# The attribute load of a graph kernel's first layer, described in elements of 768 bytes

### What is the reference?

```python
def _gatv2(x, Wl, bl, Wr, br, att, bias, src, dst, heads, outc, concat):
    xl = (x @ Wl + bl).reshape(n, heads, outc)
    e_feat = leaky_relu(xl[src] + (x @ Wr + br).reshape(n, heads, outc)[dst], 0.2)
    logits = einsum('ehc,hc->eh', e_feat, att)
    m = segment_max(logits, dst); a = exp(logits - m[dst])
    a = a / segment_sum(a, dst)[dst]
    return segment_sum(xl[src] * a[:, :, None], dst) + bias
...
h = relu(ln(gatv2(x, ...1))); h = relu(ln(gatv2(h, ...2))); h = relu(ln(gatv2(h, ...3)))
x = layernorm(x + h)
...
sums = segment_sum(edge_attr, dst)          # [206250, 96] -> [6250, 96]
e_aggr = sums / maximum(cnt, 1)
h = concat([x, e_aggr, u[batch]]) @ W1 + b1  # batch norm over the nodes, relu, @ W2 + b2
x = layernorm(x + h)
```

### Which lines change?

The load's source and destination are each 9984 contiguous bytes per partition, 128 partitions. The change limits the last dimension of the descriptors to 2 x 96 x 4 = 768 bytes, so that each partition's stretch is described as 13 elements. Bytes, addresses, place in the program and semaphores stay.

```diff
             def load_attributes(k, q):
                 ch = sp.value_load(tab[0:1, bass.ds(2 * k, 1)], min_val=0, max_val=N_CHUNKS - 1)
                 sp.dma_start(ea[:, q, :, :].rearrange("p t f -> p (t f)"),
-                             edge_attr[bass.ds(ch, 1), :, :].rearrange("a p n -> (a p) n")).then_inc(ea_loaded[q], 16)
+                             edge_attr[bass.ds(ch, 1), :, :].rearrange("a p n -> (a p) n"), max_dma_last_dim=2 * D_EDGE * 4).then_inc(ea_loaded[q], 16)
```

### What did one profiled run look like?

One profiled execution on the slowest core, in us unless ns is written; L12 is line 12 of the kernel. 1 busy time (PEld: TensorE's weight loads), 2 busy tenths in 40 slices (PEclk: granted clock), 3 DMA queues, 4 the chain that ended last, 5 costly groups with the idle time before them and its releaser, 6 DMA issues.

```text
span 8030.0 us, 110754 instructions
## 1 busy us (share of the span) xinstructions
PE 5206.1 (65%) x25454; PEld 4303.8 (54%) x25454; DVE 5191.8 (65%) x16258; ACT 4323.3 (54%) x10701; POOL 4769.5 (59%) x4843
## 2 busy tenths in 40 slices
PE   5777777777777656666666666655665665665556
PEld 2666666666666645555555555544554554554444
DVE  3666666666666667777777776756666666666666
ACT  2555555555555455555555555545555555555546
POOL 1656666566656466666666666656666666666640
PEclk7787877777778766776766666766677667667666
DMA  4333333333333222222222222222222222222221
GB/s 125 82 91 90 88 85 91 90 88 85 91 90 86 73 56 59 60 59 59 59 60 58 59 60 59 61 47 55 54 55 54 54 54 55 55 55 55 54 51 48
DMA packets 416364, 543.36 MB, mean 68 GB/s; under 512 B 136173, under 2 KB 325155, under 8 KB 408365
## 3 DMA queue, kind: packets, MB, share of 16 engines
q0 software_dynamic: 154752, 327.15, 18.2%
q1 hardware_dynamic: 261549, 215.52, 9.4%
HBM read 483.66 MB, written 58.58 MB: 68 GB/s over the span
## 4 chain that ended last, share of the span: by engine, by line
DMA 39%; POOL 29%; issue 26%; PE 2%; DVE 2%; POOLq 1%; ACT 1%; SPq 0%; DVEq 0%; ACTq 0%
DMA xl_g<-xl_tab,edges 39%; POOL xl_g L703 29%; PE PS L871 1%; PE PS L731 1%; PE PS L799 0%; POOLq L698 0%; DVE ea L1161 0%; POOLq L701 0%; DMA ea<-state 0%; PE PS L730 0%; ACT msg L1035 0%; DMA digit_tab<-S 0%; POOLq L693 0%; PE PS L869 0%; PE PS L790 0%
## 5 line engine op out<-in xcount | busy, mean ns | idle before, releaser
L703 POOL DMA_INDIRECT xl_g<-xl_tab,edges x4836 | 4768.7, 986 | 2997.8 <-issue 2259.0
L799 PE MATMUL PS<-msg,S 128*128 128x137 f32 x9672 | 1863.4, 362 | 1193.5 <-DVE msg L1319 1192.8
L799 PEld LDWEIGHTS PS<-msg,S 128*128 128x128 f32 x9672 | 1701.9, 259 | 1357.2 <-issue 1141.8
L1220 DVE TENSOR_TENSOR z<-PS,xl_g 128x528 f32<-128x528 f32 x1302 | 865.2, 665 | 2238.1 <-DMA xl_g<-xl_tab,edges 2215.8
L771 PE MATMUL PS<-xr_w,ST 128*128 128x132 f32 x9672 | 1854.7, 350 | 53.6 <-DVE z L1220 42.6
L955 ACT ACTIVATE distT<-PS,neg_node 128x512 f32<-128x512 f32 x1302 | 842.8, 647 | 1859.7 <-PE PS L761 1858.3
L771 PEld LDWEIGHTS PS<-xr_w,ST 128*128 128x128 f32 x9672 | 1696.4, 257 | 167.3 <-issue 97.4
L932 ACT ACTIVATE dist<-node_row,neg_dst 128x128 f32<-128x128 f32 x4836 | 1534.4, 386 | 0.0
L761 PE MATMUL PS<-digits,digit_w 2*128 2x512 bf16 x1302 | 585.5, 450 | 736.4 <-ACT distT L955 652.4
L1227 DVE SCALAR_TENSOR_TENSOR am<-z,att_relu 128x512 f32<-128x512 f32 x1302 | 854.3, 656 | 6.5
L935 ACT ACTIVATE S<-dist 128x512 f32<-128x512 f32 x1302 | 780.4, 599 | 41.1
(11 more groups left out here) (227 smaller groups left out, 3895.4 us busy)
## 6 DMA issues: line engine op xcount, KB each, us to landing
xl_g<-xl_tab,edges POOLq DMA_INDIRECT x4836, 2.5
ea<-edge_attr SPq DMA_DIRECT2D x62, 1248.0 KB, 6.7
xr_w<-xr_tab SPq DMA_DIRECT2D x186, 66.0 KB
dst_r<-dst_rows SPq DMA_DIRECT2D x186, 64.0 KB
node_row<-node_id SPq DMA_DIRECT2D x186, 64.0 KB
state<-t_new SPq DMA_DIRECT2D x126, 68.0 KB
st_old<-state SPq DMA_DIRECT2D x124, 68.0 KB
state<-st_new SPq DMA_DIRECT2D x124, 68.0 KB
```

Of the source, the lines that this page charges most:

```text
L703: pool.indirect_dma_start(xl_g[:, q, t, :], None, xl_tab[stage][:, :], bass.IndirectOffsetOnAxis(idx[:, q, t:t + 1], 0))\
L799: last = pe.matmul(agg_ps, S[:, q, t, :], msg[:, t, :], start=t == 0, stop=t == TILES - 1)
L1220: dve.tensor_tensor(out=z[:, (q + g) % 2, 0:n, :], in0=zp[(q + g) % 2][:, 0:n, :], in1=xl_g[:, q, a:a + n, :], op=ALU.add).then_inc(z_done ...
```

### How long did it take before?

| | |
|---|---|
| median of 3 runs | 8038.11 us (8028.0 to 8052.52) |
| profiled execution, time and span | 8031.81 us, 8030.0 us |
| busy: PE, DVE, ACT, POOL | 65%, 65%, 54%, 59% |
| software queue (gathers): packets, MB, share of 16 engines | 154752, 327.15, 18.2% |
| hardware queue (all else): packets, MB, share of 16 engines | 261549, 215.52, 9.4% |
| packets under 8 KB, of all | 408365 of 416364 |

### Did it help?

About level: a run takes 0.32% more time than it did.

The changed kernel takes 8068.9 us (median of 13 runs, 8052.3 to 8083.4) against 8042.44 us before (13 runs, 8025.86 to 8053.41): ratio 1.0032, 95% interval 1.0024 to 1.0041. It became slower by about 26 us, where 136 us of gain were forecast. The profiled execution's span is 8064.7 us.

A forecast was written before the change was run, and what follows sets the result against it. The prediction took GpSimd's gathers to bound the kernel. It took 62 x 2.2 = 136 us off 8038 for 7902 us, 8 times in 10 between 7850 and 7990; 8 us allowed for a longer load cost nothing.

The forecast's parts named there:

- That gathers bound the kernel: Whole kernel: GpSimd's gathers, their landing, execution and the gap between them, make up 94% of the span.
- 3.1 us of excess per item: First layer: the gather issued right behind the attribute load holds the chain 5.65 us in the mean, usually 2.5 us.
- 2.5 us off the gathers per microsecond: First layer against second, which lacks this load: 42.3 against 39.8 us per item, from 369 and 392 gathers in 600 us.
- 0.5 us per whole-row element: Attribute load: 128 elements of 9984 bytes are eight per DMA engine, each taking some 0.5 us.
- That the queues take turns by element: DMA engines: with 768 byte elements a gather's row waits a thirteenth as much; its excess drops from 3.1 to perhaps 0.7 us.
- gain of 2.2 us per item: First layer: the held gather's smaller excess saves 2.2 us per item (between 1.5 and 2.7), 136 us over 62 items.
- The other side: First layer: engines serve the load ahead of the gather; smaller elements add 1 us per item, 8100 us; slower by over 0.3%: 0.07.

### Why was the prediction wrong?

**The main cause.** The change made the load slower to serve and freed no gather. Gathers of source rows bound the first layer, and once per item a gather is issued behind the attribute load. It is held until most of that load has been served, and cutting the load into 768 byte elements inside the one transfer did not change that. The packet records show it directly: around each load no gather packet started for 3.7 us before and 3.5 us after the change (medians of the longest pause), until 75% and 70% of the load's packets had started. Cut into 768 byte elements, the load takes 13 x 36 = 468 ns per partition instead of 375 ns, which is 8 x 93 ns = 0.74 us more per DMA engine, and it lands in 7.4 us instead of 6.7 (medians of all 62 loads). The held gather on the chain grew from a mean of 5.36 to 6.05 us, which for 62 items would be 43 us; the spans of the two profiled executions differ by 34.7 us and the medians by 26.5 us. The last step is the choice of execution: the profiled one of the kernel before took 8031.81 us where the median is 8042.44. The 8 us between 43 and 34.7 are not accounted for.

**That gathers bound the kernel: right.** With the load cut down to one tile in 26 (the sums of the other attributes are then left out), and nothing else altered, the kernel took 7891.79 us against 8071.58, so 2.90 us per item of the load are on the path. The forecast had read 3.1 us of excess per item off the held gathers, and 2.5 us off the gathers per microsecond; both were good readings. Its 0.5 us per whole-row element was near too: eight of them took 3.57 us of an engine, 0.45 us each.

**That the queues take turns by element, so that a row waits for a thirteenth as much: the step that failed.** The forecast had the excess of the held gather shrink from 3.1 to 0.7 us by the finer elements. Against the usual 2.6 us it was 2.8 us before in the mean of the first layer, and it rose to 3.5. So the gain of 2.2 us per item, from which the forecast was added up, was a loss of 0.43 us. The hint was in the trace before the change: the load issued at 1040.85 us was in at about 1047.3, and the gather issued at 1042.51 landed after it, at 1048.51. With 8 rows per engine on each side that fits turns of one row each, and it fits waiting for the whole load as well; the forecast took the first without a row that told them apart. The pause in the gather packets told them apart already in that trace: with turns by element they would have started all through the load. What each run adds:

- Elements of 384 bytes, twice as many again: if a gather waited by the element it would wait least here; it was held 6.10 us and the kernel was slower, 8120.77 us against 8071.58. Part of that loss is another effect: SyncE's next issue took 3.6 us instead of 0.36, and the small loads behind it came 3.3 us later.
- The same 768 byte elements, in thirteen transfers that SyncE issues over 6.6 us, so that the engines are not full (share 0.8): 7937.97 us against 8071.58, 134 us of the 180 that the load costs are gone. Bytes, elements and queue are those of the change; what differs is that the load comes in separate transfers, over a longer time. Before 90% of the load's packets had started, 54 gather packets had started, against 11 with the change.
- Whole rows, but in eight transfers of 16 partitions, which tripled an element's time to 1121 ns: the hold grew to 8.01 us and the kernel to 8229.81 us against 8060.4. Yet with the engines full 44 gather packets got in, against 9 in the kernel before. So separate transfers let gathers in; what cost here is that each turn lay behind elements of more than 1 us.
- Half of the bytes, as the same number of elements: 2.02 us of packets per engine instead of 3.57, and the kernel is 1.88 us per item faster. Turns by element and waiting for the load both forecast a gain near this, so it does not tell them apart.
- The change itself on a second chip: slower again, ratio 1.0027.

**The other side was named, and its size was off.** The strongest way to a slower kernel was put as engines serving the load ahead of the gather whatever its element size, at 1 us per item and 8100 us. That is what happened, at 0.33 to 0.43 us per item; its premise, a load longer by 1 us, was nearly met (0.7 us in the landing over all loads, 0.9 us from 1000 to 1600 us). It had been given a chance of 0.07.

**What stays open.** Why a single transfer holds the gathers is not shown. In thirteen transfers the load was both cut and issued more slowly than it is served, and how much of the gain is due to each was not measured. The hold is not strictly to the load's last byte: with 384 byte elements the load landed 1.8 us later than as whole rows, while the gathers were held 0.74 us longer. The Trainium skill, DMA: Bandwidth & Descriptors, Queues, rings and completion order, says that an engine changes queues at packet boundaries, where a packet holds typically 9 to 17 descriptors and at most 64. By that rule the eight rows per engine of the kernel before may be a single packet, which would hold the gather to its end as measured, and 104 or 208 elements must be several, between which a gather could get in; that would fit the partial relief with 384 bytes and not the rise with 768. The trace does not show which descriptors form one packet, so the rule is neither confirmed nor refuted here. Whole rows in separate transfers without a backlog were not measured, since taking 16 partitions at a time slowed the elements themselves.

### What carries over to other kernels?

When a large transfer holds up small latency-bound ones on the same DMA engines, first ask how long it takes to serve, and what sets that: bytes, time per element, and whether the transfer uses all partitions. Here, cutting it into smaller elements inside one transfer only added service time. Cutting it into thirteen transfers over all partitions, issued more slowly than they are served, gave back 134 us of 180, with the smaller elements' cost included. A collision in a trace (two transfers that end together) does not tell by what rule the engines share. Look whether the small transfer's packets start while the large one's are being served; if that can't be seen, price both rules, and give the worse one the chance that the evidence leaves it.

### What did the runs show of the hardware?

- The time of an element is close to linear in its bytes: 384 bytes took 22 ns, 768 took 36, 4992 took 192 and 9984 took 375 (medians in the traces). That is about 7 ns per element and about 27 bytes per ns, worked out from these four, so 768 byte elements serve at 21.3 bytes per ns and whole rows at 26.6. The same line gives 21 ns for 384 bytes and 35 ns for 768, close to both, so there is no step between them.
- Loading 16 neighbouring partitions at a time made each 9984 byte element take 1121 ns instead of 375, at a DMA share that looked full (1.05) with 156 GB/s moved. The share of busy time does not tell such a slowdown from work; the GB/s beside it does.
- Describing the load in more elements cost SyncE little in the load's own issue: 406 ns instead of 354, for 13 and for 26 elements per partition alike. But with 26 the issue behind it took 3.6 us (median) instead of 0.36, and with 13 it did not.
- One transfer of 1248 KB kept gather packets of the other queue from starting for 3.7 us (whole rows) and 3.5 us (768 byte elements), medians of the longest pause. The same bytes as thirteen or as eight transfers let them start all through.
